# Matmuls added in TensorE's waits around an int8 layer and a layer norm, and a bias added earlier, in an eight-core transformer tower

### Which function is being tuned?

```python
def _L0_ffn_ref(x, weight_t, bias):          # x: layer norm of h; 192 features
    x_int8 = jnp.clip(jnp.round(x / 0.02), -128, 127).astype(jnp.int8)
    acc_i32 = jnp.matmul(x_int8, weight_t, preferred_element_type=jnp.int32)
    return acc_i32.astype(jnp.float32) * jnp.float32(0.02 * 0.01) + bias
...
h = h + _L0_attn_ref(_layernorm(h), ...)
h = h + _L0_ffn_ref(_layernorm(h), L0_ffn_weight_t, L0_ffn_bias)
h = h + _L1_attn_ref(_layernorm(h), ...)
```

### Which lines change?

The adding of the bias to `h` moves from behind the rounding to ahead of it, behind a wait until the norm has read `h`. TensorE runs one warm-up matmul more before the product, four behind it, eleven in place of eight at the start of the third norm, and two behind its transposes.

```diff
         def quant_dve(dve, ch):
+            dve.wait_ge(cnt("normed_ready").sem, cnt("normed_ready", TURNS[2] * TILES).done(TILES - 1))
+            for t in range(TILES):
+                ch.step(nc.vector.tensor_tensor(tile_h(h, t), tile_h(h, t), const("bias_int8")[0:ROWS[t]], ALU.add))
             for j in range(TPAIRS):
                 own = slice(2 * j * P, min((2 * j + 2) * P, TOKENS))
                 dve.wait_ge(cnt("xT_ready").sem, cnt("xT_ready", TURNS[2] * TPAIRS).done(j))
                 ch.do(nc.vector.tensor_scalar(xT[:, :, own], xT[:, :, own], -128.0, 127.0, ALU.max, ALU.min))
                 nc.vector.tensor_scalar(quantised[:, :, own], xT[:, :, own], MAGIC, MAGIC, ALU.add, ALU.subtract).then_inc(cnt("quant").sem, 1)
-            for t in range(TILES):
-                ch.step(nc.vector.tensor_tensor(tile_h(h, t), tile_h(h, t), const("bias_int8")[0:ROWS[t]], ALU.add))
             ch.settle()
...
         def quant_pe(pe):
-            warm(5, BANKS - 1)
+            warm(6, BANKS - 1)
             pe.wait_ge(cnt("weight_cast").sem, cnt("weight_cast").done(0))
...
                 last.then_inc(done.sem, 1)
+            warm(4, BANKS - 1)
...
             quant_pe(pe)
             stage.end()
-            ln_pe(pe, 3)
+            ln_pe(pe, 3, warmed=11, after=2)
             stage.end()
```

### Where does the old version spend its time?

One profiled execution on the slowest core, in us unless ns is written; L12 is line 12 of the kernel. 1 busy time (PEld: TensorE's weight loads), 2 busy tenths in 40 slices (PEclk: granted clock), 3 DMA queues, 4 the chain that ended last, 5 costly groups with the idle time before them and its releaser, 6 DMA issues.

```text
span 627.1 us, 9063 instructions; the slowest of 8 cores (619.0 to 627.1 us)
## 1 busy us (share of the span) xinstructions
PE 519.0 (83%) x3283; PEld 403.1 (64%) x3283; DVE 440.4 (70%) x809; ACT 334.6 (53%) x697; POOL 120.7 (19%) x151
## 2 busy tenths in 40 slices
PE   2745489178998999998877787997999999989996
PEld 2313278134757999856556543997468857679995
DVE  2378966665757998766699975576486356689985
ACT  0666763522376786457655621653254435677771
POOL 0000000021410000046367723000363215000000
PEclk9956599687999999996567789999899999999999
DMA  8999999899500444400000000397000000014100
GB/s 253 325 348 344 337 348 342 305 332 324 183 2 2 176 177 170 178 5 1 1 0 1 1 0 1 137 314 254 1 2 3 1 2 1 1 27 178 61 1 15
DMA packets 9421, 80.80 MB, mean 129 GB/s; under 512 B 1281, under 2 KB 1826, under 8 KB 2466
## 3 DMA queue, kind: packets, MB, share of 16 engines
q1 hardware_dynamic: 9378, 80.23, 37.5%
HBM read 80.00 MB, written 0.23 MB: 128 GB/s over the span
## 4 chain that ended last, share of the span: by engine, by line
PE 55%; DVE 26%; DMA 5%; ACT 5%; issue 5%; DVEq 1%; POOL 1%; ACTq 0%; SPq 0%; PEldq 0%; POOLq 0%; PEld 0%
PE bank L1649 9%; PE bank L1615 9%; PE bank L310 5%; DMA slot<-in_wte 4%; DVE arena L2568 4%; PE bank L1295 3%; DVE wte_parts L490 3%; PE bank L733 3%; DVE arena L2556 2%; PE bank L1892 2%; PE bank L1888 1%; PE bank L1903 1%; PE bank L1283 1%; PE bank L699 1%; DVEq L2605 1%
## 5 line engine op out<-in xcount | busy, mean ns | idle before, releaser
L310 PE MATMUL bank<-resident 128*128 128x512 bf16 (+1 forms) x318 | 83.8, 397 | 24.3 <-POOL rounded L2195 9.3
L1649 PE MATMUL bank<-split_mem 128*128 128x304 f32 x480 | 74.3, 304 | 7.1 <-DVE split_mem L1770 3.9
L1615 PE MATMUL bank<-split_mem 128*128 128x304 f32 x480 | 75.6, 306 | 1.0 <-ACT wide L1692 1.0
L1649 PEld LDWEIGHTS bank<-split_mem 128*128 128x128 f32 x480 | 69.1, 190 | 8.2 <-issue 4.3
L1615 PEld LDWEIGHTS bank<-split_mem 128*128 128x128 f32 x480 | 69.9, 191 | 1.8 <-ACT wide L1692 1.5
L310 PEld LDWEIGHTS bank<-resident 128*128 128x128 bf16 x318 | 30.1, 102 | 61.5 <-issue 19.9
L462 ACT ACTIVATE slot<-slot 128x896 f32<-128x896 f32 x45 | 42.1, 938 | 13.4 <-DMA slot<-in_wte 13.4
L490 DVE TENSOR_REDUCE wte_parts<-slot 128x3 f32<-128x2688 f32 x12 | 35.3, 2951 | 15.4 <-DMA slot<-in_wte 15.4
L1770 DVE TENSOR_TENSOR split_mem<-wide,split_mem 128x608 fp32r<-128x608 f32 x48 | 37.9, 790 | 9.9 <-ACT split_mem L1681 9.3
L2209 POOL TENSOR_TENSOR arena<-arena 128x608 f32<-128x608 f32 x24 | 35.7, 1487 | 24.7 <-DVE arena L2556 15.5
L2568 DVE TENSOR_TENSOR_SCAN arena<-arena,bank 128x304 f32<-128x304 f32 x48 | 35.0, 771 | 4.0 <-ACT arena L2446 2.1
(11 more groups left out here) (390 smaller groups left out, 1169.0 us busy)
## 6 DMA issues: line engine op xcount, KB each, us to landing
slot<-in_wte SPq DMA_DIRECT2D x27, 1344.0 KB, 16.6
slot<-in_experts SPq DMA_DIRECT2D x24, 1344.0 KB, 7.6
late<-in_late SPq DMA_DIRECT2D x1, 3360.0 KB, 28.0
late<-in_wo SPq DMA_DIRECT2D x1, 1728.0 KB, 17.0
slot<-in_wte SPq DMA_DIRECT2D x3, 448.0 KB, 10.1
rest<-in_rest SPq DMA_DIRECT2D x1, 1281.0 KB, 12.9
arena<-in_patches SPq DMA_DIRECT2D x1, 912.0 KB
arena<-in_w_emb SPq DMA_DIRECT2D x1, 576.0 KB
```

The source lines that it names most:

```text
L310: nc.tensor.matmul(bank[:, b, first:], constants[:, 0:P], constants[:, first:], start=True, stop=True)
L1615: last = nc.tensor.matmul(bank[:, n % 4, 0:TOKENS], r32(w), r32(x), start=(i == 0), stop=(i == len(pairs) - 1))
L1649: last = nc.tensor.matmul(bank[:, y, 0:TOKENS], r32(w2[:, f, own:own + P]), r32(x), start=(e == 0 and f == 0 and i in (0, 3)), stop=(e == ...
```

### How fast was the old version?

| | |
|---|---|
| median of 3 runs | 626.66 us (625.9 to 628.41) |
| profiled execution | 628.88 us |
| its span, slowest core (4) | 627.1 us |
| busy on core 4: TensorE, VectorE, ScalarE | 83%, 70%, 53% of the span |
| share of the chain that ended last: TensorE, VectorE | 55%, 26% |

### Did it help?

Run time stayed within half a per cent, down by 0.27%.

| | before | after |
|---|---|---|
| median | 627.58 us (20 runs) | 626.25 us (20 runs) |
| ratio after to before | | 0.9973, 95% interval 0.9963 to 0.9984 |
| profiled execution | 628.88 us | 625.25 us |
| spans of its cores | 619.0 to 627.1 us | 619.6 to 623.4 us |
| mean clock of its cores | 0.892 to 0.911 | 0.906 to 0.911 |

By the ratio the kernel gains 1.7 us (0.27%), a small but measured gain, within the 0.5% to which the forecast gave its largest chance.

What follows compares the result with a forecast made beforehand. TensorE mostly waits on short VectorE and ScalarE steps, then its clock falls at L733; the slowest core sets the time. Core 4's and 7's clock gains plus 0.2 us of chain give about 2.3 us: 626.7 to 624.4 us, range 621.4 to 627.2.

Steps and rivals of the forecast that it cites:

- the 0.5% to which the forecast gave its largest chance: Whole kernel: time within 0.5% of before, chance 0.57; faster by over 0.5% had 0.36, slower 0.07.
- The clock fall goes away: Projections at L733: fall gone or smaller on most cores; core 4 gains 3.4 us, core 7 only 1.7 us.
- The reason: Ahead of L733: added warm-up matmuls, 0.24 us each, fill TensorE's idle time before its clock falls.
- The bias had been counted as chain only: Quantised layer: bias adds (0.88 us) fit VectorE's idle 0.93 us ahead of the clipping; final adds directly follow the sums.
- The chain's term: Quantised stage's end: VectorE ends some 0.6 us sooner, but TensorE's four matmuls end about 142.6 us; 0.1 to 0.3 us kept.
- The slowest core sets the end: Whole kernel: core 7, 0.5 us behind core 4, gains only 1.7 us and sets the end; sum about 2.3 us.
- The way to slower: Third norm: clock falls before the eleven matmuls, taking 5.2 us where 2.7 are free; L733's fall stays; about 629 us.

### Why was the prediction right in direction and mechanism, and what it had wrong?

The main cause of the gain is the clock of TensorE. Before, it stood at 1.2 instead of 2.4 GHz for part of the stretch around layer 1's projections on six of eight cores; after, on none. The stretch from the quantised layer's norm to the norm behind layer 1's attention takes 41.37 us in the kernel before where the clock holds and took 43.08 in the mean of its cores; it takes 41.43 now. Of these 1.65 us, 1.46 lie in layer 1's attention, where nothing but the clock changed: 31.19 us in the mean before, 29.73 now. That is one execution of each kernel. Over all executions (the changed kernel's are of an earlier series) the mean clock moves the same way as the time, apart from what the early bias takes out of the chain:

| kernel (executions) | mean core span, us | mean clock |
|---|---|---|
| thirteen warm-up matmuls fewer (10) | 625.62 | 0.8939 |
| before (32) | 623.35 | 0.9026 |
| early bias alone (11) | 622.37 | 0.9033 |
| added matmuls alone (12) | 622.32 | 0.9055 |
| changed, without the six matmuls that end the two stages (11) | 621.31 | 0.9064 |
| changed (15) | 621.31 | 0.9082 |

- **The clock fall goes away.** Forecast for most cores; it went on all six. Core 4 was to gain 3.4 us: its projections and what follows went from 33.12 to 29.74 us.
- **The reason.** The forecast named TensorE's idle time ahead of the fall. Taking thirteen warm-up matmuls out of the kernel before, with VectorE's chain as it was, made the clock fall on all eight cores and cost 0.36% (1.0015 to 1.0057). With the added matmuls alone the clock held through layer 1's attention on all eight cores, although the chain was 0.2 us longer than in the kernel before where its clock held.
- **The bias had been counted as chain only.** The early bias alone took 0.5 us out of the chain on six of eight cores, and out of TensorE's waiting there. In its one profile the falls went from six cores to two, but over its executions the mean clock rose by only 0.0007, within its uncertainty of 0.0016; so how its 1.0 us is shared between chain and clock stays open. In mean core span each half alone gave 1.0 us, both together 2.0. Each half's own ratio of the slowest cores, 0.9985, has an interval that holds 1.
- **The chain's term.** Of some 0.6 us that VectorE would end sooner by the early bias, the forecast kept 0.1 to 0.3 us. It came out at nothing. VectorE ended 0.5 us sooner, as the bias adds took 1.04 us in the gap where 0.88 were reckoned and the clipping began 0.15 us later. The quantised stage became 0.2 us shorter, as its four last matmuls ended 0.4 us behind VectorE, not ahead of it. But the two matmuls behind the third norm's transposes, priced at nothing, made that stage 0.2 us longer, 4.25 to 4.46. Without these six matmuls the two stages took 6.9 to 7.1 and 4.25 us on seven cores, and the kernel was no faster for it beyond the interval (0.9963, 0.9947 to 0.9980), as one core's clock fell and its third norm took 5.56 us.
- **A wait that the forecast left out.** GpSimd, which prepares layer 1's operands during the quantised stage, is waited for at the stage's end too, besides TensorE, VectorE and ScalarE. Where the quantised weight arrived late, its last instruction came 0.24 us before the next statistics and set the end. That was so on one core of the kernel before, on two with the early bias alone, on three with the added matmuls alone and on one without the six matmuls; no core of the changed kernel's profile has it. An early bias gains nothing there, and without matmuls at the stage's end TensorE waited 1.3 to 1.6 us and the clock fell on three of these four cores; with them it waited 0.6 to 0.8 us and the clock held on all three.
- **The slowest core sets the end.** Forecast as a gain of 2.3 us, for a core that falls less than core 4; measured 1.7. Core 5 is the slowest in the profile now, with nothing gained: it had not fallen before. It started this part last (137.0 us, where others started from 134.0), as the weights that it had waited for ahead of it were there at 128.6 us, on core 0 at 126.7. Which core is the slowest changes between executions: in 32 of the kernel before it was core 1 in ten and core 4 in one. Working out the end from core 4 and core 7 of one execution came near by luck in part.
- **The way to slower,** the eleven matmuls at half clock, did not happen in the changed kernel's profile. It did on one core without the six matmuls: the eleven took 4.22 us, where 5.2 had been reckoned, and the projections behind them ran at full clock, where the fall had been expected to stay.

The profiled execution of before was longer than most of its kind (628.88 against a median of 627.58), and the two profiles differ by more than the ratio tells. Beyond the 1.7 us of the stretch its cores were 1.5 us longer in the later parts, with falls near 435 us on five cores that the changed kernel's profile lacks. Such falls stood on four cores of the kernel without the six matmuls, though its projections ran at full clock on all eight. That they belong to the change was not shown.

The Trainium skill, "TensorE: Matmul & The Clock Gate", section "What's actually happening", has the slow clock as the resting state, and that "activity releases the throttle". These traces agree: between 120 and 180 us the granted clock is 0.50 or 1.00 at any moment in all six of them, and it went down on all eight cores where matmuls were taken out.

### What carries over to other kernels?

Where a dense stage starts at half clock, the cause can lie, as here, in the short waits of the stage ahead: look at the granted clock on every core, since the fall hits some cores and spares others running the same program. Work taken off the chain that TensorE waits for and matmuls put into its waits each gave 1.0 us of mean core span here. Look on every core at which engine ends a stage: one that is rarely last, as GpSimd here, can cost a core its gain and its clock. Matmuls that stand last before a common wait delayed it here by 0.2 to 0.3 us, and kept the clock up on cores where another engine was late; the two about cancelled. One profile doesn't tell what holds on most cores, so take the mean clock over many executions beside it.

### What did the runs show of the hardware?

- The clock falls without a long wait: on core 4 of the kernel before no idle time of TensorE between 135 and 147 us was longer than 1.33 us, and on none of the six cores that fell was one longer than 1.62 us from the first matmul of the quantised stage to the fall. The Trainium skill, "TensorE: Matmul & The Clock Gate", section "A second HAM failure mode: psum-queue depth-cycling", tells of a clock that goes down and up where TensorE idles briefly and often between groups of matmuls, there in a kernel that cycles through PSUM banks. The trace agrees that short idle times suffice.
- Once down, it comes back late, though TensorE is busy without a break: in the kernel with thirteen warm-up matmuls fewer the projections start at 147.02 us on core 2 at 2.3 us for four matmuls, and the first four at full speed (1.19 us) start at 154.61.
- When the clock changes isn't tied to the work alone: in one execution of the kernel before, the mean clock at 148 to 152 us was 0.50 on cores 1 and 4, 0.67 to 0.92 on cores 0, 2, 3 and 7, and 1.00 on cores 5 and 6.
- A third level shows outside the part that was changed: in each of the four experiments' traces the granted clock was 0.81 on two or four of cores 0 to 3 for 3.6 to 9.2 us, near 94 us or between 594 and 600 us. What it costs was not measured.
- A stage end behind matmuls can cost more than their last end in the trace tells. Behind two of them the projection started 0.34 us after ScalarE's last instruction, and 0.09 us after it without them, although by the trace both engines had ended within 0.01 us of each other. The profile models the ends of matmuls, so what the 0.25 us are is open.
